# A two-block graph kernel whose second block takes its destination rows from on-chip sums

### What is the reference?

```python
h = relu(layernorm(x))
residual = h                                   # inside the attention net
for i in range(2):
    g = relu(graph_norm(h))                    # statistics over all nodes
    xl, xr = g @ Wl[i], g @ Wr[i]              # 4 heads of 64
    f = leaky_relu(xl[src] + xr[dst] + ea @ We[i])   # edges and one self loop per node
    alpha = softmax of (f . att[i]) over each destination
    h = mean over heads of segment_sum(xl[src] * alpha, dst) + bias[i]
x = x + (h + residual)
h = relu(layernorm(x))
x = x + mlp(h, mean over incoming edges of mlp(h[src], edge_attr))
```

### Which lines change?

- Block 1's base pass no longer adds the bias. The values stage scatters only what an edge sum changes against the base row, without the bias; a copy of ScalarE evicts it. The same stage makes, for every edge, the sums on the chip again (one more matmul per chunk), multiplies them by a mark "last edge of its destination" on VectorE, and leaves them in the edge buffer's lower half.
- Block 2 gathers only the source rows, last chunk first, into a ring of 28 chunks. A backward scan on VectorE spreads each kept sum over all edges of its destination. The bias goes into the norm's coefficients.
- Block 2 has no base pass; its values stage scatters changes into a table that block 1's logits stage has filled with the bias. The table of means is filled with zeros in block 2's logits stage and no longer ahead of it.
- The last dense pass (dense_final, new) loads four tables: input, first table, base table and changes. It makes block 2's base rows itself (turn, relu, matmul), adds all and norms.
- Some loads for the set-up of edges move from the first dense pass into block 1's program, on ScalarE's queue.

```diff
-                gather_edges(nc, block, held, m, b, w, clear=b == NBLOCKS - 1)
...
-                gat_base(nc, block, held, m, b)
...
+                gather_sources(nc, block, held, m, w)
+                table_stats(nc, block, held, m, 1)
...
+                gat_logits(nc, block, held, a, m, 1, m["MEAN"], None)
...
-            dense_norm(nc, block, held, m, "h2", [a["x"], m["T"][2], m["T"][0]], m["XA"], m["H2"], stats=False)
+            dense_final(nc, block, held, a, m)
...
+def gather_sources(nc, block, held, m, ctx):
+        for i, c in enumerate(reversed(range(NCH))):
...
+            if i >= AHEAD:
+                pool.wait_ge(m["source_turned"], i - AHEAD + 1)
+            for j in range(CT):
+                t = c * CT + j
+                pool.indirect_dma_start(m["G"][i % AHEAD][:, j, :], None, m["T"][1][:, :],
+                                        bass.IndirectOffsetOnAxis(ap=m["gidx"][:, t, 0:1], axis=0)).then_inc(landed[k], 16)
...
 gat_logits (RING = 4), SyncE:
+            def load(i):
+                k, at = i % RING, slice(order[i] * CH, (order[i] + 1) * CH)
+                if i >= RING:
+                    sp.wait_ge(logit, i - RING + 1)
+                sp.dma_start(DA[k][C:C + DE, :], a["ea16T"][:, at]).then_inc(loaded[k], 16)
+                if back:
+                    sp.dma_start(CB[k][C:P, :], m["goes_back_row"][at].partition_broadcast(C)).then_inc(loaded[k], 16)
...
+            for i in range(NCH):
+                if i + RING - 1 < NCH:
+                    load(i + RING - 1)
+                clear(i)
+                sp.wait_ge(kept, i + 1)
                 for n in range(PARTS):
+                    sp.dma_start(m["logits_row"][n, :, order[i] * CH:(order[i] + 1) * CH], LR[i % 2][n * LANE:n * LANE + H, :]
+                                 ).then_inc(stored[i % 2], 16)
...
 gat_logits, VectorE:
+            def spread_back(i):
+                dve.wait_ge(loaded[i % RING], LOADED * (i // RING + 1))
+                if i >= 2:
+                    dve.wait_ge(hidden, 2 * (i - 1))
+                if i:
+                    dve.wait_ge(spread, i)
+                nc.vector.tensor_tensor_scan(SC[i % 2][C:P, ::-1], CB[i % RING][C:P, ::-1], chunk(i, slice(C, P))[:, ::-1],
+                                             SC[(i - 1) % 2][C:P, 0:1] if i else 0.0, ALU.mult, ALU.add).then_inc(spread, 1)
...
+            for i in range(NCH):
+                if i + 2 < NCH:
+                    differ(i + 2)
+                if back and i + 3 < NCH:
+                    spread_back(i + 3)
+                set_apart(i)
...
 gat_values (RING = 3), SyncE:
                 if c >= RING:
                     sp.wait_ge(weighted, c - RING + 1)
-                    sp.wait_ge(summed, c - RING + 1)
+                    sp.wait_ge(marked if onward else summed, c - RING + 1)
...
-                sp.dma_start(CB[k][:, :], m["cont_row"][at].partition_broadcast(C)).then_inc(loaded[k], 16)
+                sp.dma_start(CB[k][0:C, :], m["goes_on_row"][at].partition_broadcast(C)).then_inc(loaded[k], 16)
+                if onward:
+                    sp.dma_start(CB[k][C:P, :], m["last_row"][at].partition_broadcast(C)).then_inc(loaded[k], 16)
...
 gat_values, TensorE, mix(c):
+                if onward:
+                    if c >= 2:
+                        pe.wait_ge(marked, c - 1)
+                    nc.tensor.matmul(pass_bank[c % 2][C:P, :], m["wrow"][:, :], HT[:, c * CH:(c + 1) * CH],
+                                     start=True, stop=True).then_inc(passed, 1)
...
 gat_values, VectorE:
+            def mark(c):
+                dve.wait_ge(passed, c + 1)
+                nc.vector.tensor_tensor(HT[C:P, c * CH:(c + 1) * CH], pass_bank[c % 2][C:P, :], CB[c % RING][C:P, :],
+                                        ALU.mult).then_inc(marked, 1)
+
             weigh(0)
             for c in range(NCH):
                 if c + 1 < NCH:
                     weigh(c + 1)
                 add_up(c)
                 if c:
-                    put_out(c - 1)
-            put_out(NCH - 1)
+                    if not onward:
+                        put_out(c - 1)
+                    else:
+                        mark(c - 1)
...
+def dense_final(nc, block, held, a, m):
...
+                sp.dma_start(T1[k][0:p, 0:t, :], of(m["T"][1], s)).then_inc(loaded[k], 16)
+                if s >= 2:
+                    sp.wait_ge(added, s - 1)
+                    sp.wait_ge(centred, s - 1)
+                    sp.wait_ge(sum_stored[k], 16 * (s // 2))
+                for to, table in ((T0, m["T"][0]), (DY, m["DY"]), (X, a["x"])):
+                    sp.dma_start(to[k][0:p, 0:t, :], of(table, s)).then_inc(loaded[k], 16)
```

More of the change, by code:

```diff
@@ L45 @@
 GATHERED = 16 * 2 * CT
+AHEAD = 28
+COLS = 8
 PARTS, LANE = 3, 32
@@ L67, in build @@
         m["bank"] = [ctx.enter_context(nc.psum_tensor(f"bank{n}", [P, 512], F32)) for n in range(8)]
-        m["T"] = [dram(f"table_x{n}", [N, C]) for n in range(NBLOCKS + 1)]
+        m["T"] = [dram(f"table_x{n}", [N, C]) for n in range(NBLOCKS)]
+        m["DY"] = dram("table_dy", [N, C])
         m["H2"] = dram("table_h2", [N, C])
@@ L74, in build @@
         m["alpha_row"] = dram("alpha_row", [H, EP])
-        m["cont_row"] = dram("cont_row", [EP], BF16)
+        for n in ("goes_on", "last", "goes_back"):
+            m[f"{n}_row"] = dram(f"{n}_row", [EP], BF16)
         m["ident"] = sb("ident", [P, P])
@@ L110, in build @@
         m["b1a"], m["b1b"], m["b2b"] = sb("b1a", [C, 1]), sb("b1b", [P, 1]), sb("b2b", [P, C])
[L112 to L116, removed]
         with programs(nc) as (block, held):
@@ L308, in setup_loads, with setup_scratch, _ @@
     return loads
+def setup_scratch(nc, block, held, a, m, ctx):
+    for name, shape, dt in (
+            ("pt", [P, 2, TILES], I32), ("rows", [RT, 3, RG, P], I32), ("attributes", [P, E // 8], F32),
+            ("wl2", [P, NBLOCKS, H * C], F32), ("wes", [P, NBLOCKS, H * C], F32), ("attrow", [P, NBLOCKS, H * C], F32)):
+        m[name] = ctx.enter_context(nc.sbuf_tensor(name, shape, dt))
+    m["fetched"], = sems(held, nc, "scratch", "fetched")
+    loads = [(m["pt"][:, :, :], a["dst_pt"]), (m["rows"][:, :, :, :], a["dst_rows"])]
+    for s in range(8):
+        at = slice(s * DE, (s + 1) * DE)
+        loads += [(m["attributes"][at, :], a["ea16T"][:, s * (E // 8):(s + 1) * (E // 8)]),
+                  (m["wes"][at, :, :], a["We"].rearrange("b d n -> d b n"))]
+    for b in range(NBLOCKS):
+        loads.append((m["attrow"][:, b, :], a["att"][b].rearrange("h c -> (h c)").partition_broadcast(P)))
+        loads += [(m["wl2"][r * C:(r + 1) * C, b, :], a["Wl"][b]) for r in range(2)]
+    m["fetches"] = 16 * len(loads)
+    @block.scalar
+    def _(act):
+        for to, of in loads:
+            act.dma_start(to, of).then_inc(m["fetched"], 16)
 def setup_edges(nc, block, held, m, ctx):
@@ L625, in _, with norm_coefficients @@
             two_by_two(dve, NSUP, count, tail=True)
-def norm_coefficients(nc, block, held, m, stage, weight, bias, mean_scale, chunks=None):
+def norm_coefficients(nc, block, held, m, stage, weight, bias, mean_scale, chunks=None, shift=None):
     with ExitStack() as ctx:
@@ L670, in _ @@
             step(nc.vector.tensor_tensor(AB[0:C, 0:1], t, w, ALU.mult))
+            if shift is not None:
+                step(nc.vector.tensor_tensor(scaled, scaled, v[:, 8:9], ALU.subtract))
             step(nc.vector.tensor_tensor(t, scaled, AB[0:C, 0:1], ALU.mult))
@@ L732, in _, with gat_base @@
         last.then_inc(dotted, 1)
-def gat_base(nc, block, held, m, b):
-    stage = f"gb{b}"
-    source, table = m["T"][b], m["T"][b + 1]
+def gat_base(nc, block, held, m):
+    stage = "gb"
+    source, table = m["T"]
     with ExitStack() as ctx:
@@ L883, in _ @@
                     at = t * P + side * C
-                    pool.indirect_dma_start(m["HT"][:, at:at + C], None, table[:, :],
+                    pool.indirect_dma_start(m["HT"][:, at:at + C], None, m["T"][0][:, :],
                                             bass.IndirectOffsetOnAxis(ap=m["gidx"][:, t, side:side + 1], axis=0)
                                             ).then_inc(landed[k], 16)
-    if clear:
+def gather_sources(nc, block, held, m, ctx):
+    m["G"] = [ctx.enter_context(nc.sbuf_tensor(f"gs_rows{k}", [P, CT, C], F32)) for k in range(AHEAD)]
+    m["landed"] = landed = pair(held, nc, "gs", "landed")
+    m["source_turned"], = sems(held, nc, "gs", "turned")
+    @block.gpsimd
+    def _(pool):
+        for i, c in enumerate(reversed(range(NCH))):
+            k = i % 2
+            if i >= 2:
+                pool.wait_ge(landed[k], 16 * CT * (i // 2))
+            if i >= AHEAD:
[4 more added lines that the diff above has]
+                                        bass.IndirectOffsetOnAxis(ap=m["gidx"][:, t, 0:1], axis=0)).then_inc(landed[k], 16)
@@ new lines, in gat_logits, with bufs, chunk @@
+def gat_logits(nc, block, held, a, m, b, table, fill):
```

(197 more changed lines are left out.)

383 lines of the change are left out of this document (270 added, 113 removed).

### Where does the old version spend its time?

The page is one execution under the profiler, slowest core; times in us unless marked ns, Lnnn a source line. Parts: engine busy times, 40 slices in busy tenths (PEclk is TensorE's granted clock), DMA queues, the critical chain, the costliest instruction groups (busy, mean ns, idle before and its releaser), DMA issues. The chain is left out here.

```text
span 2898.5 us, 26245 instructions
## 1 busy us (share of the span) xinstructions
PE 1670.0 (58%) x6568; PEld 910.1 (31%) x6568; DVE 1244.0 (43%) x1625; ACT 756.9 (26%) x1078; POOL 1741.4 (60%) x1691
## 2 busy tenths in 40 slices
PE   2347987662878545799762788500045543334976
PEld 2346332220333235633221233200012223333655
DVE  8843432116555343344215555369711123332556
ACT  3324653331000002466431000012222221111544
POOL 7677777770577677777770477734577747773000
PEclk7678998886898777999886899855566665556987
DMA  7446111120444295611111444268622210112547
GB/s 247 163 164 244 37 35 32 31 30 19 135 135 132 75 365 191 231 38 39 33 32 22 123 134 132 89 275 340 273 50 53 52 30 26 31 34 95 204 152 268
DMA packets 152817, 347.07 MB, mean 120 GB/s; under 512 B 48504, under 2 KB 73664, under 8 KB 152600
## 3 DMA queue, kind: packets, MB, share of 16 engines
q1 hardware_dynamic: 75740, 180.84, 18.7%
q10 hardware_dynamic: 23884, 106.04, 10.0%
q0 software_dynamic: 53104, 59.19, 8.7%
HBM read 239.15 MB, written 112.59 MB: 121 GB/s over the span
## 5 line engine op out<-in xcount | busy, mean ns | idle before, releaser
L884 POOL DMA_INDIRECT edge_channels<-table_x,gidx x800 | 765.8, 957 | 278.8 <-issue 265.4
L1267 POOL DMA_INDIRECT table_x<-gv_out,sidx x400 | 393.1, 983 | 318.9 <-DVE gv_out L1241 200.3
L1196 PE MATMUL bank<-gv_weighted,wout 128*64 128x512 f32 x400 | 218.4, 673 | 89.2 <-DVE gv_weighted L1226 88.9
L1318 PE MATMUL bank<-ident,eh_gathered 128*128 128x128 f32 x200 | 48.0, 385 | 358.6 <-DMA eh_gathered<-table_h,gidx 358.5
L1267 POOL DMA_INDIRECT table_mean<-em_out,sidx x200 | 201.8, 1009 | 87.9 <-issue 61.7
L957 PE MATMUL bank<-edge_channels,wself 128*128 128x512 f32 x400 | 240.2, 733 | 0.2
L1043 DVE SCALAR_TENSOR_TENSOR gl_apart<-bank,gl_self 128x512 f32<-128x512 f32 x200 | 138.3, 692 | 224.8 <-PE bank L965 224.8
L1293 POOL DMA_INDIRECT eh_gathered<-table_h,gidx x200 | 188.8, 944 | 70.0 <-issue 62.4
L965 PE MATMUL bank<-gl_difference,wedge 80*128 80x512 f32 x400 | 198.2, 618 | 0.0
L1034 DVE TENSOR_TENSOR gl_difference<-edge_channels,gl_destination 64x512 f32<-64x512 f32 x100 | 68.3, 683 | 293.1 <-ACT gl_destination L998 293.1
L1438 PE MATMUL bank<-w2a,em_summed 65*128 65x65 f32 x400 | 91.8, 421 | 175.4 <-DVE em_summed L1412 175.4
(11 more groups left out here) (201 smaller groups left out, 3269.7 us busy)
## 6 DMA issues: line engine op xcount, KB each, us to landing
gv_alpha<-alpha_row SPq DMA_DIRECT2D x400, 128.0 KB
h_sum<-in_x SPq DMA_DIRECT2D x26, 960.0 KB, 6.6
gb_rows<-table_x ACTq DMA_DIRECT2D x26, 960.0 KB, 7.5
table_x<-gb_next ACTq DMA_DIRECT2D x26, 960.0 KB, 9.4
h_more<-table_x SPq DMA_DIRECT2D x26, 960.0 KB, 8.6
edge_channels<-table_x,gidx POOLq DMA_INDIRECT x800
table_x<-h_out ACTq DMA_DIRECT2D x13, 960.0 KB, 4.1
ts_rows<-table_x ACTq DMA_DIRECT2D x13, 960.0 KB, 8.5
```

Source lines behind the costliest of these rows:

```text
L884: pool.indirect_dma_start(m["HT"][:, at:at + C], None, table[:, :], bass.IndirectOffsetOnAxis(ap=m["gidx"][:, t, side:side + 1], axis=0)). ...
L1196: last = nc.tensor.matmul(unit_bank[c % 2][0:C, :], m["wout"][:, f, :], V[c % 2][:, f, :], start=f == 0, stop=f == 1)
L1267: pool.indirect_dma_start(table[:, :], bass.IndirectOffsetOnAxis(ap=m["sidx"][:, t:t + 1], axis=0), OE[k][:, j, :], None, bounds_check=N - ...
```

### How fast was the old version?

| what | us |
|---|---|
| median of 3 runs (lowest to highest) | 2899.67 (2898.66 to 2903.07) |
| the profiled execution, and its span | 2900.32, 2898.5 |
| GpSimd busy; gathers of both blocks (800, mean 957 ns, with 0.30 idle between two) | 1741.4; 765.8 |
| first gather of block 1 starts | 132.89 |
| scatters of block 1 start; last one of block 2 starts | 744.9; 1879.8 |
| last softmax instruction of block 1, of block 2 | 723.7, 1601.2 |
| additions of the last dense pass, first and last start | 1902.7 to 2081.6 |
| loads of the row of marks, 760 to 960 us (one a chunk) | 39 in 200 us |
| small load of a chunk's edge attributes, issue to landing | 1.7 |

### What was predicted before the run?

Loads waiting inside the loops of block 1's values and block 2's logits, and DMA in the final dense pass, were taken to bound the kernel: 2900 + 185 + 25 + 50 = 3160 us, range 3080 to 3250.

### Did it help?

Run time went up by 13.2%.

The changed kernel took 3284.01 us (median of 4 runs, 3275.77 to 3289.70), the kernel before 2901.08 us beside it: a ratio of 1.1318, 95% interval 1.1292 to 1.1345. The profiled execution has a span of 3282.8 us, against 2898.5.

What follows compares the result with a forecast made beforehand.

Steps and rivals of the forecast that it cites:

- Both loops: Block 1's values at about 8.8 us a chunk and block 2's logits at about 9.5, with loads waiting inside each loop.
- Values of block 1: Block 1's values stage: loads wait for the mark three chunks earlier, 8.8 us a chunk against 5.1, +185 us.
- Logits of block 2: Block 2's logits stage: load waits for the previous chunk's logits and stores, 9.5 us a chunk, 475 us, net +25 us.
- Its largest term: Block 2's logits: 4.1 us from the end of a chunk's subtraction to the load's issue, within 9.5 us a chunk.
- issues and landing: Block 2's logits: two load issues and their landing take about 2.6 us of the 9.5 us a chunk.
- the 535 us: Kernel before: block 2's logits were put at about 535 us after block 1, against 560 with the change.
- The last dense pass: Final dense pass: near DMA's limit with five tables a step; six make its 190 us about 235 to 245, +50 us.
- What was expected to be saved: Block 2's logits: about 190 us saved if the loads stayed ahead of both loops.
- the other side: Whole kernel: loads stay ahead, values cost nothing more, logits save about 190 us, end 2760 us; faster by over 0.2%: 0.07.

### Why was the prediction right in kind and too low in size?

The forecast was a loss, 3160 us with a range of 3080 to 3250. The loss was larger, 3284 us, outside the range. Both loops that it named were there. Of the 124 us that it was short, 105 lie in block 2's logits and 25 in the last dense pass; block 1's values took 4 us less than forecast, and all other stretches together changed by 2 us.

**Main cause of the outcome.** The change moved two sets of loads into the loops of the stages that use them. In block 1's values, a chunk's buffers became free with a marking that VectorE does right before the weighing that needs their next load; in block 2's logits, a row of marks came to be needed three chunks sooner in program order than the rest of that load, which is issued behind the stores of earlier logits. In both, the ring was as long as it had been (3 and 4), and no time was left for the load. With one more buffer in the values and a ring of 6 in the logits the same change takes 2798.2 us in place of 3284.0 and is faster than the kernel before, ratio 0.9632 (0.9612 to 0.9651). The kernel before, with nothing changed but that ring in block 1 cut from 3 to 2, lost 134 us in the same way.

**Values of block 1: right.** The forecast was 8.8 us a chunk from issues of 0.6 us, landing, weighing, scan and mark, and +185 us. From the first to the last marking (743.8 to 1178.2 us, 49 steps) a chunk took 8.9 us, and the stretch grew by 181 us. With only the ring of this stage lengthened to 4 the kernel took 3097.0 us, and the stage's scatters ran for 257.6 us, as in the kernel before (258.3).

**Logits of block 2: the step that failed.** The forecast was 9.5 us a chunk, 475 us in all, and +25 us for the block. Its largest term, 4.1 us from the end of a chunk's subtractions to the issue of the next load, was read in the kernel before, where TensorE ran without a pause at a granted clock of 1.00. The forecast put at nothing what the wait itself does to TensorE. In the changed kernel TensorE stood still for 4.6 us, came back at a granted clock of 0.50, its 1.2 GHz level, and four records of the projection took 3.75 us where they took 1.88; in every second chunk the matmuls of the logits were slow as well. The piece took 6.9 and 5.9 us in turn, 6.4 us in the mean of 46 chunks. These 2.3 us more in each come to 106 us, about as much as the 105 us that the forecast missed here. This split is read from the trace; no run held the clock fixed. Other terms were off by less: issues and landing took 3.0 us and not 2.6, and the 535 us that the forecast gave the kernel before, from block 1's last scatter to the end of these logits, were 545 to their last subtraction. The backward scans came 11.9 us apart (1287.9 to 1837.3 us, 46 steps), so the block lost 130 us and not 25. With the longer ring the clock in the stage rose from 0.78 to 1.00 and the scans came 5.4 us apart. A loop that waits costs the wait and, on top, the slower matmuls that the wait brings.

The Trainium skill, on its page "TensorE: Matmul & The Clock Gate", section "HAM oscillation — how this bites in real kernels", describes a matmul loop that waits for a load in each pass and so starts each pass at the lower clock. This trace agrees, with 0.50 after the pause of 4.6 us, and 1.00 throughout once the pause was gone.

**The last dense pass: too small, and for another reason.** The forecast took it for limited by DMA, with six tables a step in place of five: +50 us. It grew by 75 us, with the DMA engines less busy than before (0.76 against 0.83 over 160 us of each). For about half of this it was again a load without time. A step's loads waited for the centring and for the store of the sums of two steps earlier. Both follow that step's mean, and its last sums stood, in TensorE's order, behind a turn that waits for the loads of the step between; the centring stood, in GpSimd's order, behind a joining that waits for the same loads. Turning GpSimd's order alone changed nothing (3287.9 us), both orders together took 37 us away (3246.8 us) and left VectorE busy 157 of 160 us. The other 38 us were not taken apart by a run.

**What was expected to be saved was there.** Fewer gathers and no base pass in block 2 were forecast to be worth about 190 us if the loads stayed ahead. With both rings lengthened, the stretch from block 1's last scatter to block 2's softmax took 423.7 us in place of 598.0, 174 us less. The forecast of 2760 us for the other side was 38 us below the 2798 us of that kernel; a dense pass that cost 71.5 us there, and not 50, is 21 us of this, and 16 us is the saving that was counted too high.

### What carries over to other kernels?

When a step is added to a pipelined loop, count the loads' lead anew: take the last instruction that frees the buffer, the first that needs its next content, and see what stands between the two in program order. If it is nothing, issue and landing are in the loop; one more buffer puts a whole pass of the loop between them. Do it for each engine's order, since an engine that works one list can tie a step to the loads of the next. Two such loops of about one length can hide each other: here breaking one gave 3287.9 us against 3284.0, breaking both 3246.8. And price matmuls in a loop that waits at the lower clock, here 3.75 us against 1.88 for the same four.

### What did the runs show of the hardware that was not expected?

Some operations of VectorE and GpSimd hold each other up for whole instructions. In the last dense pass of the kernel with both orders turned, GpSimd's centring and VectorE's scaling start 0.2 us apart, and VectorE's ends 2.0 us after GpSimd's (the timeline of that kernel):

```profile
2281.58 3.40 POOL L1512 TENSOR_TENSOR df_centred<-df_sum,df_rows 128x1920 f32<-128x1920 f32 x1 [7.12 <-DVE df_rows L1543]
2281.78 5.22 DVE L1560 SCALAR_TENSOR_TENSOR df_out<-df_centred,df_rows 128x1920 f32<-128x1920 f32 x1
2284.94 6.17 POOL L1505 TENSOR_TENSOR df_first<-df_first,df_change 128x1920 f32<-128x1920 f32 x1
...
2286.92 2.14 DVE L1549 TENSOR_REDUCE df_rows<-df_squares 128x30 f32<-128x1920 f32 x1
...
2289.10 2.05 DVE L1551 TENSOR_SCALAR df_rows<-df_rows 128x30 f32<-128x30 f32 x1
```

The joining that follows took 6.17 us beside the rest of the scaling and 4.25 us in the kernel after, where it ran apart from the scaling. An operation on 128x30 values took 2.05 us and ended within 0.05 us of that joining's end (2291.11 us); in the kernel after, where it did not fall beside the joining, its median was 0.18 us. Not every operation waits: VectorE's reduction at 2286.92 ran beside the joining in 2.14 us, and its median is 2.14 in the kernel after too. The Trainium skill's page "SBUF — State Buffer", section "Who interferes with whom", says that the two engines share a pair of ports as an exclusive lock, so that the second to issue waits for the first to finish. These rows agree.
